# Graph attention over eight cores: engine orders rewritten around GpSimd's shift, the probability sums and the Wv loads

**Profile.** The page is one execution under the profiler, slowest core; times in us unless marked ns, Lnnn a source line. Parts: engine busy times, 40 slices in busy tenths (PEclk is TensorE's granted clock), DMA queues, the critical chain, the costliest instruction groups (busy, mean ns, idle before and its releaser), DMA issues.

```text
span 440.2 us, 5691 instructions; the slowest of 8 cores (432.2 to 440.2 us)
## 1 busy us (share of the span) xinstructions
PE 403.1 (92%) x1780; PEld 328.8 (75%) x1780; DVE 295.4 (67%) x287; ACT 165.6 (38%) x189; POOL 220.2 (50%) x119
## 2 busy tenths in 40 slices
PE   7999999698999997999998997999999998599993
PEld 7777788476887876788787886788788786488873
DVE  2679787467658488555848578464757658787734
ACT  4532231434241533415150525405242423655620
POOL 0698233579373528426546346454737232477510
PEclk9999999879999997999999999799999999899998
DMA  7900212200000011001000002011000000001000
GB/s 223 311 16 9 88 48 86 83 0 1 0 2 0 0 49 48 26 1 25 0 0 1 0 14 83 1 25 25 0 1 0 1 1 1 23 1 26 0 1 25
DMA packets 4780, 13.73 MB, mean 31 GB/s; under 512 B 528, under 2 KB 784, under 8 KB 4752
## 3 DMA queue, kind: packets, MB, share of 16 engines
q1 hardware_dynamic: 4608, 13.11, 9.7%
q10 hardware_dynamic: 144, 0.26, 0.2%
HBM read 13.11 MB, written 0.26 MB: 30 GB/s over the span
## 4 chain that ended last, share of the span: by engine, by line
PE 61%; DVE 12%; issue 10%; ACT 6%; DMA 5%; POOL 4%; DVEq 1%; ACTq 0%; POOLq 0%; SPq 0%
PE ps_o L376 15%; PE ps_ring L319 11%; PE ps_ring L367 8%; PE ps_ring L345 6%; PE ps_ring L324 5%; PE ps_ring L371 5%; DVE logits L924 3%; PE ps_ring L290 3%; PE ps_ring L349 3%; DVE keymax L938 3%; PE ps_o L454 2%; DMA staging<-wv 2%; POOL wv_lo L784 2%; DVE p_sum L984 2%; ACT logits L633 2%
## 5 line engine op out<-in xcount | busy, mean ns | idle before, releaser
L821 POOL TENSOR_TENSOR p_sum<-p_sum,logits 128x512 f32<-128x512 f32 x24 | 31.1, 1294 | 79.5 <-ACT logits L633 79.5
L959 DVE TENSOR_TENSOR p_lo<-logits,p_hi 128x1024 fp32r<-128x1024 f32 x32 | 44.0, 1374 | 38.5 <-ACT p_hi L639 38.5
L650 ACT ACTIVATE z_hi<-ps_ring 128x1024 fp32r<-128x1024 f32 (+1 forms) x35 | 29.1, 853 | 107.4 <-PE ps_ring L371 107.4
L806 POOL TENSOR_TENSOR logits<-logits,maxes 128x1024 f32<-128x1024 f32 x24 | 64.0, 2683 | 2.7 <-ACT maxes L626 2.7
L908 DVE TENSOR_TENSOR qk_lo<-ps_ring,qk_hi 128x1024 fp32r<-128x1024 f32 (+1 forms) x34 | 34.6, 1032 | 39.7 <-ACT qk_hi L618 39.7
L938 DVE TENSOR_TENSOR keymax<-keymax,logits 128x512 f32<-128x512 f32 x48 | 54.5, 1134 | 6.6 <-DVE logits L924 4.2
L823 POOL TENSOR_TENSOR p_sum<-p_sum,logits 128x512 f32<-128x512 f32 x24 | 50.0, 2084 | 3.4
L618 ACT ACTIVATE qk_hi<-ps_ring 128x1024 fp32r<-128x1024 f32 (+1 forms) x34 | 29.1, 874 | 56.3 <-PE ps_ring L324 56.3
L367 PE MATMUL ps_ring<-p_hi,xa_hi 128*128 128x512 f32 x128 | 41.6, 406 | 9.3 <-DVE logits L924 5.5
L924 DVE TENSOR_TENSOR logits<-ps_ring,bias 128x1024 f32<-128x1024 f32 (+1 forms) x39 | 39.4, 1026 | 14.5 <-PE ps_ring L349 14.2
L633 ACT ACTIVATE logits<-logits 128x1024 f32<-128x1024 f32 x32 | 33.8, 1057 | 32.8 <-DVE logits L954 18.6
(11 more groups left out here) (153 smaller groups left out, 745.9 us busy)
## 6 DMA issues: line engine op xcount, KB each, us to landing
staging<-x_t SPq DMA_DIRECT2D x4, 512.0 KB, 5.4
bias<-adj_t SPq DMA_DIRECT2D x4, 512.0 KB, 13.6
wo_raw<-wout SPq DMA_DIRECT2D x8, 256.0 KB, 2.7
staging<-wv SPq DMA_DIRECT2D x4, 512.0 KB, 3.4
staging<-x_n SPq DMA_DIRECT2D x4, 512.0 KB, 3.4
logits<-wk_t SPq DMA_DIRECT2D x3, 512.0 KB, 9.0
logits<-wk_t SPq DMA_DIRECT2D x2, 256.0 KB, 4.1
wo_raw<-wq_t ACTq DMA_DIRECT2D x1, 256.0 KB, 4.1
```

The source lines that it names most:

```text
L806: pool.tensor_tensor(tile, tile, maxes[h][:, :].unsqueeze(1).to_broadcast([P, WIDE // R, R]), ALU.subtract).then_inc(shifted, 1)
L959: dve.tensor_tensor(p_lo[h][:, :, :].rearrange("p s e -> p (s e)"), logits_of(i, h)[:, :], p_hi[h][:, :, :].rearrange("p s e -> p (s e)"), ...
```

**Timings so far.**

- median of 3 runs: 439.7 us (438.79 to 442.44)
- the profiled execution: its time, span of the slowest core: 441.71 us, 440.2 us
- spans of the eight cores: 432.2 to 440.2 us
- PE, DVE, POOL, ACT busy, share of the span: 92%, 67%, 50%, 38%
- PE share of the chain that ended last: 61%
- DMA, mean: 31 GB/s

**Computes.**

```python
q, k, v = [(x @ W).reshape(h, n, d) for W in (Wq, Wk, Wv)]   # n = 2048, d = 256, h = 8
a = einsum('hnd,hmd->hnm', q, k) * d ** -0.5 + adj + adj
a = where(adj == 0, -1000000.0, a)
a = where(adj == 0, 0.0, softmax(a))
out = einsum('hnm,hmd->hnd', a, v).transpose(1, 0, 2).reshape(n, h * d)
x = layernorm(x + out @ Wout)
```

**Modification.** Each engine's list is rewritten. GpSimd's shift and its cut of the next pair's x wait for VectorE's maxima joins of the item before. Wv is loaded into four free logits tiles, not through the staging tile, and the first shift stands ahead of the cut of x. ScalarE takes the second z cut of an item in the next slot, and the exponentials ahead of the q cuts. VectorE takes both q cuts ahead of the probability cuts and joins a pair's sums one slot sooner. The order of the last item's stages changes, and VectorE takes half of the last sums from GpSimd. Each head's sums have their own semaphore. The arithmetic is the same.

```diff
+    wv_raw = logits[LOGITS - CP:]
...
+    BY_POOL_TILES = 2 * BY_DVE + 1
...
-        for g in range(CP + 2, ITEMS):
+        for g in range(CP + 2, ITEMS - 1):
             order += [("q", g, 0), ("q", g, 1), ("s", g, 0), ("s", g, 1), ("z", g - Z_LAG, 0), ("z", g - Z_LAG, 1)]
+        g = ITEMS - 1
+        order += [("q", g, 0), ("q", g, 1), ("s", g, 0), ("z", g - Z_LAG, 0), ("z", g - Z_LAG, 1), ("s", g, 1)]
...
+    def maxes_after(i):
+
+        p, c = divmod(i, CP)
+        return p * STEPS + 2 * c + (2 if c == CP - 1 else 1)
...
         def load_wv(c):
-            sp.dma_start(staging[:, :], wv[c]).then_inc(wv_in, 16)
+            sp.wait_ge(wk_lo_ready, c + 2)
+            sp.dma_start(wv_raw[c][:, :], wv[c]).then_inc(wv_in[c], 16)
...
+        for c in range(CP):
+            load_wv(c)
         sp.wait_ge(xt_lo_ready, 2)
-        load_wv(0)
-        for c in range(1, CP):
-            sp.wait_ge(wv_lo_ready, c)
-            load_wv(c)
-        sp.wait_ge(wv_lo_ready, CP)
         load_xn(0)
...
     @block.tensor
...
-        stage_o(BY_DVE - 1, 0)
+        g, i = ITEMS - 1, BY_DVE - 1
+        stage_q(g, 0)
+        stage_o(i - 1, 0)
+        stage_q(g, 1)
+        stage_o(i - 1, 1)
+        stage_s(g, 0)
+        stage_z(i, 0)
+        transpose_keymax(LAST, 0)
+        stage_z(i, 1)
+        spread_maxes(LAST, 0)
+        stage_s(g, 1)
+        stage_o(i, 0)
+        stage_o_high(i, 1)
+        transpose_keymax(LAST, 1)
+        stage_o_low(i, 1)
         spread_maxes(LAST, 1)
-        stage_o(BY_DVE - 1, 1)
+        stage_z(BY_DVE, 0)
         sum_probs(LAST - 1)
-        stage_z(BY_DVE, 0)
         stage_y(LAST - 1, 0)
...
-        sum_probs(LAST)
         stage_last_o(0)
         stage_last_o(1)
+        sum_probs(LAST)
         stage_last_y()
...
     @block.scalar
...
+        for g in range(CP + 2, ITEMS - 1):
             p, c = divmod(g, CP)
             i = g - Z_LAG
             if c == 0:
+                copy_maxes(p - 1, 0)
+            cut_z(i - 1, 1)
+            if c == 0:
+                cut_q(g, 0)
+                copy_maxes(p - 1, 1)
+                exps(i, 0)
+                cut_p(i, 0)
+                exps(i, 1)
+                cut_p(i, 1)
+                cut_q(g, 1)
                 cut_xn(p - 1)
...
                 cut_o(p - 2)
                 cut_wo(p - 2, 1)
...
+            else:
+                if c == 1 and p > 1:
+                    cut_wo(p - 1, 0)
+                exps(i, 0)
+                cut_p(i, 0)
+                cut_q(g, 0)
+                exps(i, 1)
+                cut_p(i, 1)
+                cut_q(g, 1)
+            if c == CP - 1:
                 cut_xt(p + 1)
             cut_z(i, 0)
...
     @block.gpsimd
...
         def cut_xt(p):
             pool.wait_ge(xt_hi_ready, p + 1)
+            if p > 1:
+                pool.wait_ge(max_steps[1], maxes_after(p * CP - 1))
...
         def shift(i, h):
             pool.wait_ge(maxes_ready, 2 * (i // CP) + h + 1)
+            if h == 0 and i > 1 and i % CP:
+
+                pool.wait_ge(max_steps[1], maxes_after(i + Z_LAG - 1))
...
-        for c in range(CP):
-            join_masks(c)
         cut_wo(0, 0)
         cut_xt(1)
         for c in range(CP):
+            join_masks(c)
+        for c in range(CP):
             cut_wv(c)
+        shift(0, 0)
         cut_xn(0)
-        shift(0, 0)
         shift(0, 1)
...
-            if c == 0:
-                cut_xn(p - 1)
             shift(i, 0)
             shift(i, 1)
...
             if c == 0:
+                cut_xn(p - 1)
                 cut_wo(p - 2, 1)
...
+        shift(BY_DVE, 0)
         cut_xn(LAST)
         sum_probs(BY_DVE, 0)
...
         for i in range(BY_DVE + 1, ITEMS):
             sum_probs(i, 0)
-            sum_probs(i, 1)
...
     @block.vector
...
-        for g in range(CP + 2, ITEMS):
+        for g in range(CP + 2, ITEMS - 1):
             p, c = divmod(g, CP)
             i = g - Z_LAG
             if c == 0:
-                join_sums(p - 2)
+                reduce_maxes(p - 1, 1)
+            cut_z(i - 1, 1)
             cut_q(g, 0)
-            cut_p(i, 0)
             if c == 0:
                 invert_sums(p - 2)
                 make_weights(p - 2)
             cut_q(g, 1)
-            cut_p(i, 1)
+            cut_p(i, 0)
             if c == 0:
                 cut_o(p - 2)
+            cut_p(i, 1)
+            if c == CP - 1:
+                join_sums(p - 1)
             add_bias(g, 0)
-            join_maxes(g, 0)
-            add_bias(g, 1)
-            join_maxes(g, 1)
-            if c == 0:
+            if c:
+                join_maxes(g, 0)
+                add_bias(g, 1)
+                join_maxes(g, 1)
+            else:
+                add_bias(g, 1)
                 add_head(p - 2, 0)
+                join_maxes(g, 0)
                 add_head(p - 2, 1)
+                join_maxes(g, 1)
             if c == CP - 1:
                 reduce_maxes(p, 0)
             cut_z(i, 0)
-            if c == CP - 1:
-                reduce_maxes(p, 1)
-            cut_z(i, 1)
...
+            sum_probs(i, 1)
```

More of the change, by code:

```diff
@@ L89, in build_program @@
     wq_in, wk_in = sem("wq_in"), [sem(f"wk_in{piece}") for piece in range(CP + 1)]
-    adj_in, wv_in = [sem(f"adj_in{c}") for c in range(CP)], sem("wv_in")
+    adj_in, wv_in = [sem(f"adj_in{c}") for c in range(CP)], [sem(f"wv_in{c}") for c in range(CP)]
     xt_in, xn_in, wo_in, res_in = sem("xt_in"), sem("xn_in"), sem("wo_in"), sem("res_in")
@@ L105, in build_program @@
         sem("keymax_ps"), sem("rowmax_ready"), sem("maxes_ps"), sem("maxes_ready"))
-    shifted, last_shifted, exp_ready, summed = sem("shifted"), sem("last_shifted"), sem("exp_ready"), sem("summed")
+    shifted, last_shifted, exp_ready = sem("shifted"), sem("last_shifted"), sem("exp_ready")
+    summed = [sem(f"summed{h}") for h in range(2)]
     p_hi_ready, p_lo_ready = sem("p_hi_ready"), sem("p_lo_ready")
@@ L129, in fill_numbers @@
             order += [("q", r, 0), ("s", r - 1, 0), ("q", r, 1), ("s", r - 1, 1)]
-        order += [("s", CP, 0), ("s", CP, 1), ("q", CP + 1, 0), ("z", 0, 0), ("q", CP + 1, 1), ("z", 0, 1)]
+        order += [("s", CP, 0), ("s", CP, 1), ("q", CP + 1, 0), ("q", CP + 1, 1), ("z", 0, 0), ("z", 0, 1)]
         order += [("s", CP + 1, 0), ("s", CP + 1, 1), ("z", 1, 0), ("z", 1, 1)]
-        for g in range(CP + 2, ITEMS):
+        for g in range(CP + 2, ITEMS - 1):
             order += [("q", g, 0), ("q", g, 1), ("s", g, 0), ("s", g, 1), ("z", g - Z_LAG, 0), ("z", g - Z_LAG, 1)]
+        g = ITEMS - 1
+        order += [("q", g, 0), ("q", g, 1), ("s", g, 0), ("z", g - Z_LAG, 0), ("z", g - Z_LAG, 1), ("s", g, 1)]
         for i in range(BY_DVE, ITEMS):
@@ L196, in logits_of, with sums_after @@
         return logits[tile_no(i, h) % LOGITS]
-    def sums_after(i, h):
+    def sums_after(i):
         p, c = divmod(i, CP)
-        return p * 2 * (2 * CP - 1) + (h + 1 if c == 0 else 2 + (c - 1) * 4 + 2 * (h + 1))
+        return p * (2 * CP - 1) + 2 * c + 1
+    def maxes_after(i):
+        p, c = divmod(i, CP)
+        return p * STEPS + 2 * c + (2 if c == CP - 1 else 1)
     block = ctx.enter_context(nc.Block())
@@ L377, in o_product, with stage_o_high @@
                              z_of(i)[b][:, e, k, :, :], **kw)
-        def stage_o(i, k):
+        def stage_o_high(i, k):
             p, c = divmod(i, CP)
@@ L389, in stage_o, with stage_o_low @@
                         o_product(i, k, t, a, 0, e, start=c == k == a == e == 0, stop=False)
+        def stage_o_low(i, k):
+            c = i % CP
             pe.wait_ge(evicted, fill("z", i, 1) + 1)
@@ L394, in stage_o @@
             done.then_inc(o_ps, 1)
+        def stage_o(i, k):
+            stage_o_high(i, k)
+            stage_o_low(i, k)
         def stage_last_o(t):
@@ L509, in _ @@
         spread_maxes(0, 1)
+        stage_q(CP + 1, 1)
         stage_z(0, 0)
-        stage_q(CP + 1, 1)
         stage_z(0, 1)
@@ L578, in cut_wv @@
         def cut_wv(c):
-            act.wait_ge(wv_in, 16 * (c + 1))
-            act.activation(wv_hi[:, c, :, :].rearrange("p t e -> p (t e)"), staging[:, :],
+            act.wait_ge(wv_in[c], 16)
+            act.activation(wv_hi[:, c, :, :].rearrange("p t e -> p (t e)"), wv_raw[c][:, :],
                            ACT.Copy).then_inc(wv_hi_ready, 1)
@@ L628, in exps @@
         def exps(i, h):
-            if i < BY_DVE:
+            if tile_no(i, h) < BY_POOL_TILES:
                 act.wait_ge(shifted, tile_no(i, h) + 1)
             else:
-                act.wait_ge(last_shifted, tile_no(i - BY_DVE, h) + 1)
+                act.wait_ge(last_shifted, tile_no(i, h) - BY_POOL_TILES + 1)
             act.activation(logits_of(i, h)[:, :], logits_of(i, h)[:, :], ACT.Exp, scale=2.0).then_inc(exp_ready, 1)
@@ L684, in _ @@
             cut_q(r, 0)
[L685 to L689, removed]
             if r == 1:
                 cut_xt(1)
[L692 to L695, removed]
+            elif r < CP:
```

(104 more changed lines are left out.)

**Predicted.** TensorE, 92% busy, was taken to set the order almost everywhere, so only its holes and lost clock could be won. Terms of 5, 5, 6 and 4 us sum to 20: 439.7 - 20 gives 420 us, range 409 to 433.

**Effect.** The kernel now needs 5.5% less time.

The changed kernel takes 416.72 us (416.27 to 416.96, 4 runs) against 441.07 us for the kernel before in the same session: a ratio of 0.945, 95% interval 0.9398 to 0.9502, or 24.35 us less. The profiled spans are 440.2 us before and 415.3 us after.

The account below looks back on a forecast made before the run.

Parts of the forecast that it names:

- Steady slots: In steady slots, holding GpSimd's shifts until VectorE's joins are done removes TensorE's 1.1 us wait, five times; 5 us.
- Start: At the start, Wv in separate tiles and the first shift ahead of the x load gain 5 us.
- Middle crossings: At the two middle changes of pair, the denominator's sum arriving a slot earlier gains 3 us each, 6 together.
- Last item: At the last change, 361 to 392 us, a new order of scores and sums saves 4 us.
- The way to the other side: Delayed shifts stretch the cuts of z and q, ending at 449 us; slower by over 1% had chance 0.06.

**Why the prediction came out right, and where its steps were wrong.**

The change makes the kernel faster because it takes away holes before TensorE in three places, and the clock lost behind them. In five steady slots GpSimd's shift no longer collides with VectorE's joins of the maxima: with that alone the kernel before gained 7.5 us. In the start the Wv loads no longer queue through one staging tile: with that alone it gained 5.35 us. At the two crossings, where one pair of heads follows another, the rewritten lists shorten TensorE's waits, and the slowest core no longer loses its clock there (before, it took 70.5 us for the two, 6.3 more than the core whose clock stayed up; now every core takes 59.5 to 59.6). Putting the x cut (splitting the new pair's x into a high and a low part, which waits for its load) ahead of the first shift again costs the changed kernel 7.35 us.

420 us was forecast, with a range of 409 to 433, a gain of 20; 416.72 us was measured, a gain of 24.35. Direction and range were right; the cause named for the largest part was not. That the sum came this near owes something to luck, for three of its four terms were too small and the fourth too large.

- **Steady slots, 5 us forecast, 7.2 found.** The cause was right. With the shift's wait put alone into the kernel before, the two joins took 1.49 us and not 4.42, all five slots went from 23.2 to 21.76 us each, and the kernel to 433.54 from 441.07 us. The term was too small because it counted only the 1.1 us of wait per slot; the slot lost 1.43. What was not seen is that the wait is spare in the new lists: without it the changed kernel took 417.14 us, since the sums end earlier there and the shift then falls beside the probability cuts, not the joins.
- **Start, 5 us forecast, 8.0 found on the slowest cores.** The cause was right. With Wv in separate tiles alone the kernel before went to 435.72 us, 5.35 less. From first scores to item 6 the median of the eight cores went from 97.4 to 93.6 us with the tiles alone and to 90.6 with the whole change. So the tiles give 3.9 of 6.8 us there; which exchange in the lists gives the rest, no run shows.
- **Middle crossings, 6 us forecast, 11.0 found on the slowest cores (8.5 in the medians), and the step that failed.** The forecast said they gain because the denominators' sum arrives a slot earlier. The sum's early join put alone into the kernel before gave 440.26 against 439.81 us (ratio 0.9992): TensorE's wait of 2.2 us for the sum went, and it waited for VectorE's later cuts in the same crossing instead. Put back late in the changed kernel the join gave 417.26 us. What matters in the changed kernel is the place of the x cut: put ahead of the q cuts and the first shift again on ScalarE and GpSimd, and nothing else, it takes the kernel to 424.07 us, 7.35 us more, with crossings of 32.8 to 34.8 us instead of 29.7. That is not what this order cost the kernel before, for the changed kernel issues the load of x 3.1 us later in the slot. The size was also too small: the forecast counted 3.5 us of holes and 3.5 us of clock in a crossing and took 3 of these 7. On the cores whose clock had stayed up a crossing gained 2.3 us, from 32.1 to 29.8; on the slowest, whose crossings took 35.1 and 35.4 us, the clock came on top, and 5.5 us each were won.
- **Last item, 4 us forecast, 1.4 found (1.9 in the medians).** From item 15 to the end the slowest core's 84.9 us became 83.5. TensorE still waits there, 1.7 us for the maxima of the first head among others. No run took this part alone.
- **The way to the other side** (delayed shifts stretching the cuts of z and q, and the kernel ending at 449 us) did not come: beside the shift a z cut takes 1.23 us, as it does alone.

The wait, the tiles and the early join together took the kernel before to 425.25 us; the last 8.5 us need the rewritten lists. In medians over the eight cores 2.9 us of it lie in the start, 3.3 in the two crossings and 2.5 in the last item. The x cut's place is the only exchange whose taking back cost anything clear, 7.35 us in the changed kernel; moving it alone in the kernel before was not tried. So how much each exchange brings stays open.

The Trainium skill, "SBUF — State Buffer", section "Who interferes with whom", says that GpSimd's ports are one pair shared with VectorE under an exclusive lock, and that a VectorE operation with two SBUF inputs contends with a GpSimd operation that reads SBUF, while one with at most one SBUF input, outside the two-port modes, does not. The trace agrees: a join, two SBUF inputs, goes from 0.69 to as much as 2.85 us beside GpSimd, and a z cut, with one input in PSUM, stays at 1.23.

**What to carry to other kernels.**

Where one engine's operation stretches another's, ask which of its neighbours has slack: a wait that sends the pair apart and a list that moves the collision beside an operation nobody waits for were worth the same here. A wait on TensorE names the last link of a chain only; before crediting its removal, follow the same engine lists to the next link (here load of x, x cut, shift, exponential, q cut), for the hole may move a few microseconds on. Keep a transfer's consumer out of in-order lists ahead of work that is ready.

**What was not expected of the hardware.**

A hole of the same size did not always cost the clock. In the profile before, TensorE waited 2.20 us for the sums at the first middle crossing and then, on the slowest core, ran pairs of 128x512 products in 1.05 us, not 0.62, for about 5 us: the lower of its two levels. All eight cores waited the same 2.2 us there. Two of them kept a granted clock of 1.00 and took 32.0 us for the crossing, five fell to 0.95 over it and took 33.4 to 33.6, one to 0.90 and took 35.1. Windows of core 1 and of core 6, the slowest (us, then PE, PEld, DVE, ACT, POOL busy, PEclk, DMA):

```profile
150.00:182.00 32.00, 28.55 (x137) 23.12 (x136) 25.66 (x25) 12.63 (x16) 19.27 (x10) 1.00 0.12 38
150.00:182.00 32.00, 29.43 (x123) 23.80 (x122) 22.21 (x23) 12.62 (x16) 16.68 (x8) 0.89 0.11 34
```

With the Wv tiles alone all eight waited the 2.2 us again; five kept 1.00 with first crossings of 32.0 us, three fell to 0.95 with about 33.3. Why a core keeps its clock behind such a wait no run shows. It makes much of the spread between cores: before, the slowest span was 8.0 us longer than the shortest (440.2 and 432.2), 6.3 of it in the two crossings. After, all cores agree there within 0.1 us, and of the 5.3 us between the longest and the shortest span 4.1 lie ahead of the first scores.
